# Interaction tower in float32: the er load earlier in the queue, the first layer's exp behind round 0, and the fourth weighted sum one turn later

## The diff under test

The queue issues the load of er and the spill of the weighted sums directly behind the loads of the reciprocals; the block loads follow, behind a wait for the spill. On ScalarE, exp_0 and the copy of the weighted sums stand behind the exp of round 0 of layer two. On TensorE, the fourth weighted sum of a quad stands one turn later, behind the transposes, so its copy and its spill are of quad t-2.

```diff
 def turn(t, u, chunk=None):                         # SyncE
-    if step:
-        load_block(t + 1, chunk)
     if by_dma:
         store_rec(t - 1)
+        load_rec(t - 1)
+    if live(t + 5):
+        load_er(t + 5)
+    if live(t - 2):
+        spill(t - 2)
     if step:
+        sp.wait_ge(s["spilled"], t * 16 - 16)
+        load_block(t + 1, chunk)
         load_cw(t + 1, chunk)
-    if by_dma:
-        load_rec(t - 1)
...
-    if live(t + 5):
-        load_er(t + 5)
     if live(t + 2):
         load_u(t + 2)
-    if live(t - 1):
-        spill(t - 1)
...
 def keep_xsum(t):                                   # ScalarE
     act.wait_ge(s["x_summed"], t + 1)
+    act.wait_ge(s["rec_made"], min(t + 2, QUADS) if isinstance(t, int) else t + 2)
...
-    if live(t + 3):
-        exp_0(t + 3, 1 - u)
     for r in range(Q):
         if live(t):
             exp_1(t, u, r)
+        if r == 0 and live(t + 3):
+            exp_0(t + 3, 1 - u)
+        if r == 0 and live(t - 2):
+            keep_xsum(t - 2)
...
-    if live(t - 1):
-        keep_xsum(t - 1)
...
 def sums_of(t, u, r):                               # TensorE
-    if r == Q - 1 and counts(t):
-        pe.wait_ge(s["xsum_kept"], t)
+    if r == 2 and counts(t - 1):
+        pe.wait_ge(s["xsum_kept"], t - 1)
...
 def turn(t, u, fetched, chunk):
     if step:
         turn_step(t)
+    if live(t - 2):
+        xsum_of(t - 2, u, 3)
     if live(t - 1):
         sums_of(t - 1, 1 - u, Q - 1)
...
     if live(t - 1):
         xsum_of(t - 1, 1 - u, 2)
-        xsum_of(t - 1, 1 - u, 3)
```

More of the change, by code:

```diff
@@ L290, in load_block @@
                 q = t - LAG
-                if counts(q):
-                    sp.wait_ge(s["step_turned"], q)
                 sp.dma_start(xq[:], x_out[bass.ds(q - XB * chunk, 1), chunk * P:(chunk + 1) * P, :].rearrange(
@@ L330, in _ @@
             store_rows(0)
-            for t in range(-5, 1):
+            for t in range(-5, 3):
                 turn(t, t % 2)
             turn_cw1()
-            loop(1, 22, None)
+            loop(3, 22, None)
             store_rows(1)
             loop(23, 32, None)
-            sp.wait_ge(s["spilled"], 16 * 32)
             sp.wait_ge(s["cw1_turned"], 16 * 14)
@@ L341, in _ @@
             loop(55, 64, 0)
-            sp.wait_ge(s["spilled"], 16 * 64)
             loop(65, 86, 1)
@@ L345, in _ @@
             loop(87, 96, 1)
-            sp.wait_ge(s["spilled"], 16 * 96)
             loop(97, 122, 2)
-            for t in range(123, QUADS):
+            for t in range(123, QUADS + 1):
                 turn(t, t % 2, 2)
@@ L364, in _ @@
                 load_ring(i, "cw")
-            turn(QUADS, 0, 2)
+            turn(QUADS + 1, 1, 2)
             sp.wait_ge(s["spilled"], 16 * QUADS)
@@ L945, in turn @@
                     xsum_of(t - 1, 1 - u, 2)
-                    xsum_of(t - 1, 1 - u, 3)
             def clear_x():
                 pe.wait_ge(s["rec_made"], QUADS)
+                pe.wait_ge(s["xsum_kept"], QUADS - 1)
                 for b in range(NB):
```

## What the kernel has to compute

```python
# e: (512, 40, 32), gathered from 40 tables; two layers, 40 and then 200 channels in
for wq, wk, wv, cw in params:
    phi = einsum('bfk,bgk->bkfg', inputs * wk, res * wq)
    alpha = softmax(phi, axis=2)                        # over the 40 fields f
    x = alpha * transpose(inputs * wv, (0, 2, 1))[:, :, :, None]
    out = einsum('bkc,cj->bjk', x.reshape(B, K, -1), cw[0])
    outs.append(out); res = out
z = concatenate(outs, axis=1).sum(axis=-1)
h = relu(concatenate([z, dense_ctx], axis=1) @ W_top1 + b_top1)
y = relu(h @ W_top2 + b_top2) @ W_top3
```

## Baseline

| what | value |
|---|---|
| time, median of 3 | 2912.59 us |
| the profiled execution: its time, its span | 2911.25 us, 2909.4 us |
| TensorE busy | 2620.9 us (90%) |
| GpSimd busy | 2349.9 us (81%) |
| VectorE, ScalarE busy | 1973.9 us (68%), 1700.7 us (58%) |
| a turn with gathers (start of one round-0 phi, 1713.41 us, to the next, 1734.37) | 20.96 us |
| a turn without (1501.41 to 1521.32 us) | 19.91 us |
| the copy of xsum on ScalarE (L688) | 0.37 us |
| the gather of one column on GpSimd (L380) | 0.98 us |

### One profiled run, no edit

How to read it: one execution, slowest core, us unless ns; L and a number is a source line. 1 busy time by engine, 2 the same in 40 slices (tenths; PEclk the granted TensorE clock), 3 DMA queues, 4 the chain that set the end, 5 groups by cost and what they waited for, 6 DMA issues and landing times.

```text
span 2909.4 us, 103325 instructions
## 1 busy us (share of the span) xinstructions
PE 2620.9 (90%) x42256; PEld 2067.8 (71%) x42256; DVE 1973.9 (68%) x1919; ACT 1700.7 (58%) x2243; POOL 2349.9 (81%) x1444
## 2 busy tenths in 40 slices
PE   0668989889999999999999999999999999999977
PEld 0546767667777777777777777777777777777745
DVE  1356767667777777767777677677778777777630
ACT  1346666656666666666666666665666666666521
POOL 6859999978888899988888899887888888888600
PEclk9989999999999999999999999999999999999979
DMA  3321111121222222222222222222222222222222
GB/s 89 88 61 53 51 54 52 53 64 52 56 63 69 62 75 61 71 78 68 71 71 66 68 68 64 65 67 78 75 65 70 76 63 71 71 65 73 70 81 91
DMA packets 207020, 197.02 MB, mean 68 GB/s; under 512 B 52281, under 2 KB 205497, under 8 KB 206938
## 3 DMA queue, kind: packets, MB, share of 16 engines
q1 hardware_dynamic: 201818, 193.26, 23.8%
q0 software_dynamic: 5120, 2.63, 0.6%
HBM read 141.48 MB, written 62.03 MB: 70 GB/s over the span
## 4 chain that ended last, share of the span: by engine, by line
PE 43%; POOL 19%; issue 11%; DVE 9%; DMA 8%; ACT 6%; SPq 4%; ACTq 0%; DVEq 0%; POOLq 0%
PE pO L863 10%; PE pF L838 9%; PE pSX L886 6%; PE pSX L819 6%; DVE ex L542 5%; PE pF L790 5%; POOL x L439 4%; POOL pair L431 4%; DMA er<-e_rows 3%; POOL x L436 3%; POOL x L446 3%; ACT ex L664 2%; POOL stage L380 2%; DVE sum L513 2%; PE pR L874 2%
## 5 line engine op out<-in xcount | busy, mean ns | idle before, releaser
L664 ACT ACTIVATE ex<-pF 128x1600 f32<-128x1600 f32 x640 | 967.3, 1511 | 659.0 <-PE pF L838 658.4
L542 DVE TENSOR_TENSOR ex<-ex,pR 128x2000 f32<-128x2000 f32 x512 | 1121.5, 2232 | 131.5 <-PE pR L874 86.5
L838 PE MATMUL pF<-xphi,wphi 32*128 32x200 f32 x10240 | 619.4, 356 | 78.2 <-ACT ex L664 56.0
L863 PE MATMUL pO<-cw_sb,x0T 124*128 124x200 f32 (+1 forms) x3328 | 634.9, 342 | 1.5 <-ACT x0T L651 1.5
L863 PEld LDWEIGHTS pO<-cw_sb,x0T 124*128 124x128 f32 (+1 forms) x3328 | 556.6, 191 | 62.5 <-issue 60.3
L838 PEld LDWEIGHTS pF<-xphi,wphi 32*128 32x128 f32 x10240 | 422.8, 185 | 236.2 <-ACT ex L664 104.1
L527 DVE RECIPROCAL rec<-pSX 128x200 f32<-128x200 f32 x128 | 180.2, 1408 | 564.6 <-PE pSX L819 564.6
L431 POOL TENSOR_TENSOR pair<-ex 128x1600 f32<-128x1600 f32 x128 | 460.4, 3597 | 23.7 <-ACT ex L664 23.7
L439 POOL TENSOR_TENSOR x<-x,abc 128x1600 f32<-128x1600 f32 x128 | 462.6, 3614 | 10.0
L886 PE MATMUL pSX<-ex,vsel 128*32 128x200 f32 x8192 | 443.6, 335 | 0.6 <-DVE ex L542 0.6
L446 POOL TENSOR_TENSOR x<-abc 128x1600 f32<-128x1600 f32 x128 | 368.4, 2878 | 51.4 <-PE pF L790 45.2
(11 more groups left out here) (87 smaller groups left out, 2532.7 us busy)
## 6 DMA issues: line engine op xcount, KB each, us to landing
rec_bc<-r_rows SPq DMA_DIRECT2D x254, 200.0 KB
c_rows<-c SPq DMA_DIRECT2D x256, 100.0 KB
u<-c_rows SPq DMA_DIRECT2D x128, 200.0 KB, 2.4
cwq<-cw_b SPq DMA_DIRECT2D x96, 195.3 KB
x_scratch<-xsum SPq DMA_DIRECT2D x128, 125.0 KB, 2.7
xq<-x_scratch SPq DMA_DIRECT2D x96, 125.0 KB
r_rows<-rec SPq DMA_DIRECT2D x127, 50.0 KB, 1.9
ex<-cw_b SPq DMA_DIRECT2D x32, 195.3 KB
```

What stands on the lines that cost most here:

```text
L542: dve.tensor_tensor(ex[:, u, b, :, :], ex[:, u, b, :, :], pR[:, b % 2, 0:KH * G].unsqueeze(1).to_broadcast([P, Q, KH * G]), ALU.mult).then ...
L664: nc.scalar.activation(ex[:, u, :, r, :], pF[:, :, 0:KH * G], ACT.Exp).then_inc(s["exp_made"], 1)
L838: ins = pe.matmul(pF[:, b, h * G:(h + 1) * G], wphi[K * b:K * b + K, u, n:n + P], xphi[K * b:K * b + K, u, h * G:(h + 1) * G], start=True, ...
L863: ins = pe.matmul(pO[:, 0:G], x0T[0:n, ch, :], cw0_sb[0:n, ch, :], start=(ch == 0), stop=(ch == NCH - 1))
```

## Forecast, written ahead of the run

It took GpSimd and a ring of waits to bound the 60 gathering turns, TensorE the others. Terms of +40, -11 and +6 us summed to +35 us, so 2947 us, range 2895 to 2995.

## Timing with the edit

The kernel now needs 2.0% more time.

| | before | after |
|---|---|---|
| median of the timed runs | 2913.36 us (4 runs) | 2971.70 us (4 runs) |
| ratio, 95% interval | | 1.0197 [1.0173, 1.0221] |
| span of the profiled execution | 2909.4 us | 2964.3 us |
| 60 turns with gathers, sum | 1304.5 us | 1404.8 us |
| 63 turns without, sum | 1284.5 us | 1254.6 us |

The change made the kernel 2.0% slower. The sums by turn are taken from the trace, each turn from the end of one scaling of x0 on GpSimd (the product with abc) to the end of the next. The loss is all in the turns with gathers, +100.3 us; the other turns gave 29.9 us back and the tail 15.3 us.

A forecast was written before the change was run, and what follows sets the result against it.

The forecast's parts named there:

- The ring behind the transposes: Gathering turns: first product about 0.7 us later, pair sum at 9.15 us instead of 8.36; +40 us in all.
- The clock: TensorE's wait before the transposes: the prediction called it idle and gave no term for a fall of the clock.
- The turns without gathers and the end: TensorE-bound turns: shorter wait before the second product, -11 us over 56; 12 plain early turns lose 6 us; no end term.
- the right side: Whole kernel: slower, given chance 0.75, against 0.07 for within 0.2% and 0.18 for faster by over 0.2%.
- one term that held: Gathering turns: growth of 0.75 us with block steps and 0.5 us in the first 20, +40 us.
- er and exp_0: GpSimd's removed er wait: 0.1 us per gathering turn; ScalarE's exp_0 (1.58 us), moved behind round 0, delays round 1's exp.
- The strongest case against it: ScalarE and ring have slack, pair sum undelayed, only removed waits count: 0.2 us in nearly every turn, 2890 us.

## Review

### Why the prediction was right, and where its sum was wrong

**Main cause.** The kernel became 2.0% slower (2913.4 to 2971.7 us) because two of its moves together lengthened a ring of waits: the fourth weighted sum, with its copy and its spill, went from ahead of the transposes of x0 to behind them, and exp_0, the first layer's exp on ScalarE, went between the exps of rounds 0 and 1 of layer two. In the 60 turns with gathers TensorE's transposes wait for GpSimd's scaling of x0, and GpSimd's next scaling waits, through the first product, two exps and the pair sum (the sum of those exps on GpSimd), for TensorE; this closed chain is the ring. The moved sum left the free time ahead of the transposes empty (TensorE's wait there rose from 0.91 to 2.07 us in the turns shown) and stood in the ring behind them. Two costs followed: the ring grew from 21.05 to 21.8 us a turn (21.6 in the first 20), and behind the longer idle time TensorE's clock fell from 2.4 to 1.2 GHz for part of 42 of these turns, 40 of which took 23.1 to 23.6 us. Either move without the other cost little: with the load of er and exp_0 moved, but the fourth sum with its copy and spill left in place, the kernel took 2900.3 us, 0.5% less than before; with the sum moved and exp_0 left ahead of the exps it took 2921.3 us, 0.3% more.

**The ring behind the transposes (step held).** The prediction said that the first product would start about 0.7 us later, that exp_0 and the copy of the weighted sums (xsum) would then make ScalarE the limit ahead of round 1's exp, and that the pair sum would start about 9.15 us behind the transposes instead of 8.36. In a turn at full clock the product came 3.45 us behind the transposes (2.84 before) and the pair sum 9.14 us. The prediction put +40 us on this. With the whole change and 8 extra products in TensorE's wait, which kept the clock up, the turns with gathers summed to 1346.5 us, 42.0 more than before.

**The clock (missing from the sum).** The prediction counted the idle time ahead of the transposes as free. The same 67 instructions at the start of a turn had a granted clock of 0.67 on average in one turn and 1.00 in the next, and the first product came 5.06 us behind the transposes instead of 3.45. With the 8 extra products, which compute nothing that is used, the kernel took 2914.2 us instead of 2971.7: the clock cost 57 us, about as much as the whole measured loss (58 us). The Trainium skill, "TensorE: Matmul & The Clock Gate", section "HAM oscillation — how this bites in real kernels", describes such a loop, whose wait between bursts lowers the clock anew in each pass; the trace agrees in 42 of 60 turns, with GpSimd as what is waited for. The waits of the page's example are longer, about 3 to 5 us; here 2.07 us was enough, and the measurement decides. A wait as long did not always bring the fall: it came behind 2.07 us in one turn and not behind 2.06 us in the next, and what decides between the two was not tried.

**The turns without gathers and the end (mis-sized).** The prediction gave these turns -5 us in all (-11 with the block steps, +6 in the early plain ones) and nothing for the end. They gave -29.9 us, -24.0 with the block steps and -5.9 in the early ones, which got shorter, not longer. With the er load alone moved they gave 2.6 us, with the er load and exp_0 moved 12.0 us; the rest, about 18 us, came with the moved sum, its copy and its spill. Behind the transposes the sum fills a gap that TensorE had ahead of the first product, shown here in a turn with block steps of the kernel before and, second, of the kernel after (0.17 us of idle time before, none after):

```profile
2619.62 0.96 PE L838 MATMUL pF<-xphi,wphi 32*128 32x200 f32 x16 [0.17 <-ACT xqT L658]
...
2613.11 0.96 PE L834 MATMUL pF<-xphi,wphi 32*128 32x200 f32 x16
```

That this gap is all of the 18 us is not shown. A turn with block steps took 19.65 us (20.1 before). The tail, behind the last scaling, gave -15.3 us: before, TensorE waited 10.1 us there for the last block load, which was issued behind the twelve loads of the closing stage; after, it is issued ahead of them, and TensorE has no such wait. Timeline of the kernel before:

```profile
2821.04 0.79 PE L803 MATMUL pF<-cst,xq 128*125 128x128 f32 x2 [10.13 <-DMA cwq<-cw_b]
```

These gains of about 45 us and the 42 us of the ring nearly cancel, as the run with the clock held shows (2914.2 us). So the right side was in part luck: with the clock held up the same change was no slower than before (1.0003 of it), which is neither the 2947 us forecast nor the side given 0.75. About the right time (2971.7 us measured) came from one term that held, gains that were too small in the sum and one loss that was not in it.

**er and exp_0 (steps held).** The prediction counted almost nothing for the earlier load of er, since GpSimd's product behind it waits for the transposes anyway. With the er load alone moved, GpSimd's wait for er went from 259.0 to 30.6 us and that for the transposes from 45.2 to 250.8 us; the kernel took 2909.0 us, 0.17% less. With exp_0 alone moved it took 2903.5 us, 0.37% less. With the fourth sum moved, exp_0's place is worth 50 us: the whole change with exp_0 ahead of the exps took 2921.3 us. The parts do not add up, because the ring has a little slack. With the sum in place, exp_0 is as much the limit ahead of round 1's exp, but that exp ends 0.18 us before GpSimd has done its own work and turns to the pair sum. With the sum moved the first product starts about 0.6 us later and the copy stands between the exps, and GpSimd waits 0.70 us for that exp. With the sum moved and exp_0 ahead of the exps, a full-clock turn with block steps takes 21.3 us instead of 21.8, and the clock falls in 28 of 60 turns instead of 42.

**The strongest case against it (fell).** It was that the ring had slack and only the removed waits counted, for 2890 us. That is about what the change without its third part does (2900.3 us); with the sum moved too the slack, 0.18 us, was used up.

**Open.** The copy of the weighted sums adds some 0.25 us between the exps by the timeline (0.36 us long, its successor 0.25 us behind its start); its own price was not tried. Nor was the spill's place in the queue tried apart from the sum, nor the fourth sum moved by itself.

### What to carry to other kernels

In a loop where one engine waits for another each turn, look for the ring of waits that closes from one turn to the next, and move work into the wait, not behind it: here the same 1 us of products cost nothing ahead of the transposes and, behind them, lengthened every turn with gathers. Idle time of TensorE has a price of its own where it lets the clock fall; read the granted clock at the start of turns and compare like instructions of neighbouring turns. If a wait can't be shortened, work put into it, even unused, may pay, but only if it ends before the wait does.

### What the runs showed of the hardware that was not expected

Idle times of 1.57 to 2.07 us in a TensorE that was otherwise busy were enough to be followed by a fall to half clock, in about every second turn with gathers (28 of 60, typical idle time 1.57 us) or in about two of three (42 of 60, 2.07 us); with 0.91 to 1.07 us it fell in 4 and 3 of the 60. A fall cost about 1.6 us of the turn (23.4 us instead of 21.8). Matrix products in float32 were twice as long as estimated for the filling (1.4 us): 12 of 128x128 by 128x112 showed as 24 instructions and took 2.91 us.
